# Row maxima in an attention kernel: a second pair on row halves ahead of the 32-column group

### What is the reference?

```python
x = z                                              # (1, 2048, 128) f32
x = x + 0.5 * ffn(layernorm(x))                    # silu(x wg) * (x wu), then wd; hidden 384
x = x + attn(layernorm(x))
x = x + 0.5 * ffn(layernorm(x))

def attn(z):                                       # 16 heads of 64
    q = z @ wq @ fcq_w + fcq_b                     # k and v likewise
    scores = einsum('bihd,bjhd->bhij', q, k) / 8
    out = einsum('bhij,bjhd->bihd', softmax(scores), v)
    return out.reshape(b, n, 1024) @ fco_w + fco_b
```

### Which lines change?

In a body with output products the slots hold other numbers of units. Before: one each behind the first two scores, the first two products and the third scores, one behind the fourth product, and a pair behind the group (remainders); a ninth unit goes behind the fourth scores. After: nothing behind the third scores, and two behind the fourth product. Two units in one slot are made as a pair on row halves. The units stay in the same order, and all other work keeps its place.

```diff
@@ -211,7 +211,8 @@
     units = units_of_double(cycle)
     room = {"fourth scores": len(units) > 8, "fourth product": 2, "remainders": 0}
     if products_due(cycle):
-        room = {"third product": 0, "fourth scores": len(units) > 8, "fourth product": 1, "remainders": 2}
+        room = {"third scores": 0, "third product": 0, "fourth scores": len(units) > 8, "fourth product": 2,
+                "remainders": 2}
     at = 0
     for slot in UNIT_SLOTS:
         n = int(room.get(slot, 1))
```

### What did one profiled run look like?

How to read it: one execution, slowest core, us unless ns; L and a number is a source line. 1 busy time by engine, 2 the same in 40 slices (tenths; PEclk the granted TensorE clock), 3 DMA queues, 4 the chain that set the end, 5 groups by cost and what they waited for, 6 DMA issues and landing times.

```text
span 224.8 us, 4321 instructions; the slowest of 8 cores (223.7 to 224.8 us)
## 1 busy us (share of the span) xinstructions
PE 211.9 (94%) x1525; PEld 111.4 (50%) x1525; DVE 158.8 (71%) x355; ACT 176.6 (79%) x241; POOL 158.9 (71%) x159
## 2 busy tenths in 40 slices
PE   7889989899899889999999999999999999799985
PEld 7647658457553334443444444344444443344574
DVE  2798975898699556676864966768586565989652
ACT  4258989786699787888979879897897989787711
POOL 6477978460789986999889899899988989000010
PEclk9999999999999999999999999999999999999999
DMA  6860001121100000000000000000000000000000
GB/s 145 241 211 4 1 1 33 25 65 35 24 8 8 0 0 1 3 0 3 1 2 3 1 0 3 0 4 5 0 1 0 3 1 0 3 1 4 0 0 23
DMA packets 12023, 4.85 MB, mean 22 GB/s; under 512 B 8673, under 2 KB 10978, under 8 KB 12002
## 3 DMA queue, kind: packets, MB, share of 16 engines
q1 hardware_dynamic: 12002, 4.58, 9.3%
HBM read 3.36 MB, written 0.13 MB: 16 GB/s over the span
## 4 chain that ended last, share of the span: by engine, by line
PE 43%; POOL 23%; issue 16%; DVE 6%; DMA 6%; ACT 3%; SPq 2%; POOLq 0%; DVEq 0%; ACTq 0%
POOL Pl L598 21%; PE banks L1461 6%; PE banks L1177 6%; PE banks L1370 5%; PE banks L1436 4%; PE banks L1371 4%; DMA X<-in_z 4%; PE banks L1170 4%; DVE pm L925 3%; PE banks L1252 2%; PE banks L1147 2%; PE banks L1281 1%; PE banks L1185 1%; PE banks L1399 1%; PE banks L1337 1%
## 5 line engine op out<-in xcount | busy, mean ns | idle before, releaser
L598 POOL TENSOR_TENSOR Pl<-work,Ph 128x1024 f16<-128x1024 f32 (+1 forms) x54 | 112.2, 2101 | 11.0 <-ACT work L806 10.8
L925 DVE TENSOR_REDUCE pm<-banks 128x1 f32<-128x512 f32 x128 | 83.6, 688 | 35.3 <-PE banks L1177 19.2
L795 ACT ACTIVATE Ph<-banks,scales 128x1024 f16<-128x1024 f32 x59 | 66.4, 1125 | 15.6 <-PE banks L1371 15.5
L806 ACT ACTIVATE work<-banks,scales 128x1024 f32<-128x1024 f32 x63 | 70.9, 1127 | 3.0 <-PE banks L1371 1.6
L1370 PE MATMUL banks<-QQ,KK 128*128 128x512 f16 x128 | 48.7, 381 | 3.4 <-DMA QL<-shift_parts 2.7
L1371 PE MATMUL banks<-QL,K 66*128 66x512 f16 x128 | 48.6, 380 | 0.0
L1177 PE MATMUL banks<-KK,QQ 128*128 128x512 f16 x104 | 38.0, 380 | 1.3 <-DMA QQ<-QQ 0.7
L1436 PE MATMUL banks<-Ph,TT 128*128 128x512 f16 x128 | 37.2, 378 | 0.0
L1461 PE MATMUL banks<-Pl,TT 128*32 128x512 f16 x256 | 31.0, 381 | 0.3 <-POOL Pl L598 0.3
L1464 PE MATMUL banks<-Ph,ones 128*32 128x512 f16 x128 | 30.9, 381 | 0.0
L1464 PE MATMUL banks<-Pl,ones 128*32 128x512 f16 x128 | 30.9, 381 | 0.0
(11 more groups left out here) (155 smaller groups left out, 293.9 us busy)
## 6 DMA issues: line engine op xcount, KB each, us to landing
X<-in_z SPq DMA_DIRECT2D x4, 256.0 KB, 5.5
fv_bv<-in_v_heads SPq DMA_DIRECT2D x1, 516.0 KB, 8.2
fo_u<-in_fco_rows SPq DMA_DIRECT2D x1, 512.0 KB
QQ<-QQ SPq DMA_DIRECT2D x16, 32.0 KB, 1.9
QL<-shift_parts SPq DMA_DIRECT2D x28, 0.5 KB, 2.1
moved_sums<-fo_u SPq DMA_DIRECT2D x28, 1.0 KB, 2.0
fk<-in_k_heads SPq DMA_DIRECT2D x1, 260.0 KB, 6.1
fq<-in_q_heads SPq DMA_DIRECT2D x1, 260.0 KB, 6.7
```

The costliest lines, as they stand in the source:

```text
L598: nc.gpsimd.tensor_tensor(Pl[:, t % RING, part], Pf[:, t % 2, part], Ph[:, t % RING, part], ALU.subtract).then_inc(lo_ready, 1)
L795: nc.scalar.activation(Ph[:, t % RING, :].rearrange("p (k q) -> p k q", k=KPS), scores, ACT.Exp, scale=scales[:, 2:3])
L806: nc.scalar.activation(Pf[:, t % 2, :].rearrange("p (k q) -> p k q", k=KPS), scores, ACT.Exp, scale=scales[:, 2:3]).then_inc(exp_done, 1)
L925: return nc.vector.reduce_max(pm[:, block_ % 2, tile, chunk:chunk + 1], full, AXX)
```

### What were the times without the change?

| what | value |
|---|---|
| median of 3 runs | 226.03 us (225.81 to 247.61) |
| the profiled execution | 226.56 us, span 224.8 us |
| PE busy | 211.9 us (94%) |
| ACT busy | 176.6 us (79%) |
| DVE busy | 158.8 us (71%) |
| POOL busy | 158.9 us (71%) |
| chain that ended last | PE 43%, POOL 23%, issue 16%, DVE 6% |
| units as single matmuls, L1177 | x104, 380 ns each |
| maxima, L925 on DVE | x128, 688 ns each |

### What was expected?

The prediction took TensorE to bound the bodies of four steps. Waits of 0.6 us in the nine-unit bodies less 0.4 us gained in four second-half bodies gave +0.2 us, 226.2 us, range 225.2 to 227.3.

### Did it help?

The kernel needs nearly the same time, 0.32% more.

The changed kernel takes 226.72 us against 225.99 us before (medians of 22 runs each), ratio 1.0032 with a 95% interval of 1.0019 to 1.0045: 0.7 us slower, inside the range given. The profiled execution took 228.14 us, its slowest core 226.3 us.

A forecast was written before the change was run, and what follows sets the result against it.

The forecast's parts named there:

- a body's own work shrinks by 0.11 us: Bodies with output products: TensorE's sum is 0.11 us less per body, over ten bodies at most 1.1 us.
- one more change of tiling: At the added pair in each body: entering or leaving row halves costs TensorE about 0.10 us per change.
- the passes follow each other without a gap: TensorE in the bodies: passes start 0.22 us apart without a gap, so TensorE bounds them.
- the idle time of GpSimd in each body: In each body ScalarE and GpSimd show idle time, given beside TensorE as the bound; no size given.
- the four second-half bodies gain 0.4 us in all: Four later bodies with a second half: the addition is early, some 0.1 us stays in each, 0.4 in all.
- the four first-half bodies break even: Bodies taking a block's first half: TensorE waits about 0.1 us for VectorE's addition, and the gain is gone.
- each nine-unit body waits 0.3 us for the bank of the ninth unit: First two such bodies: the pair waits about 0.3 us for the reduction of the single ahead, 0.6 for both.
- The sum: Whole kernel: 0.6 us of waits less 0.4 us of gain, +0.2 us, giving 226.2 us.

### Why was the prediction right, and which of its terms were off?

The main cause: a new pair on row halves saves a pass, but its second half has to wait for a job bank that VectorE has not emptied yet, and in five of the ten bodies this turns the saving into a loss. In the second body with nine units the second half starts 0.42 us after the first, and the body takes 9.97 us against 9.66; with the ninth unit moved one slot ahead, so that its bank is empty in time, the body fell to 9.56 us. In each of the four first-half bodies (eight units, and the first half of a block's output product) the wait turns a saving of 0.11 us into a loss of 0.07 (9.60 against 9.53). There VectorE empties the bank only after a DMA has brought the row sums, and without the wait for them those bodies took 9.42 us. This accounts for 0.3 to 0.4 us of the 0.73 between the medians.

1. The prediction said that TensorE bounds the bodies and that a body's own work shrinks by 0.11 us: two passes of 0.22 out, one in, and 0.10 for one more change of tiling. Confirmed for the work: 9.42 us in the first-half bodies where the wait was taken out, 0.11 below 9.53. It also said that the passes follow each other without a gap. In the first-half bodies of both kernels two product passes take 0.70 us up to the next unit, where 0.43 would do; that gap stands ahead of the slots that change, and the saving arrived in spite of it. And it took the idle time of GpSimd in each body as a sign that TensorE alone bounds them, which fails in the first nine-unit body (4). The Trainium skill says in "TensorEngine Tiling (Array Packing)", section "Key Properties", that a change of the tiling mode drains TensorE. The trace agrees: in the second-half body of the changed kernel the pair starts 0.53 us after the start of two product passes that take 0.43.

2. It said that the four second-half bodies gain 0.4 us in all. They gain 0.33 (0.08 each, 9.25 to 9.16); with the change there alone the stretch fell by 0.32 us. The pair waits for nothing in them: on core 2 both halves start at 120.39 us.

3. It said that the four first-half bodies break even, with a wait of 0.1 us. The wait was there, and larger: it is 0.15 us on cores 1, 3, 5 and 7 and 0.2 on the others (9.57 and 9.64 us against 9.42), so each body loses 0.07 us in the mean, 0.29 us in all. Two things were left out. TensorE starts 0.06 us after the addition has ended (111.17 to 111.23 us on core 2 of the changed kernel). And the rows that the prediction read were of a core with an early DMA: from the start of the copy of the row sums to their use it takes 4.56 us on that core of the kernel before, and 4.68 on core 2 of the changed kernel.

4. It said that each nine-unit body waits 0.3 us for the bank of the ninth unit, 0.6 in all, and took nothing off for the 0.11 us that the body's work shrinks by. In the second of them the wait is 0.42 us (101.14 to 101.56 on core 2 of the changed kernel), since VectorE's reduction ends 1.09 us after the unit's start, not 1.05, and TensorE starts 0.07 us later still; less the saving, the body loses 0.31. The two errors, 0.12 us of wait too little and 0.11 us of saving left out, cancelled. The first nine-unit body has the same gap in its pair and loses nothing: this is the step that failed. There the 32-column group ends by GpSimd's remainder, before as after, so TensorE only arrived late at a wait it had anyway. In the kernel before, on core 2, the remainder ended at 92.98 us and the seventh of the group's eight passes began at 93.03. Core 2 of the changed kernel in that body:

```profile
91.02 2.13 POOL L599 TENSOR_TENSOR Pl<-work,Ph 128x1024 f16<-128x1024 f32 x1
91.07 0.39 PE L1186 MATMUL banks<-KK,QQ 64*128 64x512 f16 x1
91.49 0.39 PE L1186 MATMUL banks<-K_below,QQ 64*128 64x512 f16 x1
...
93.21 0.10 PEld L1462 LDWEIGHTS banks<-Pl,TT 128*32 128x32 f16 x2 [0.42 <-POOL Pl L599]
```

The pair is split by 0.42 us, and the group's seventh pass still waits until GpSimd ends at 93.15.

5. The sum was +0.2 us, with 226.2 as the likeliest time. The bodies add 0.31 plus 0.29 less 0.33, 0.27 us in the mean of the cores (107.57 less 107.30), and 0.4 us on cores 0, 2, 4 and 6. Two errors, 0.3 us too much for the first nine-unit body and 0.3 too little for the first-half bodies, cancelled. That the sum was near what the bodies add is therefore partly luck, and the medians moved by 0.73 us, over three times the sum.

6. The medians differ by 0.73 us, which the bodies explain by 0.3 to 0.4. The rest is not settled. It does not lie ahead of the bodies in the profiled executions: on one chip the 32-column group of the first body began at 71.05 to 71.85 us on seven of eight cores with the change and at 71.22 to 72.72 without. The metric is the slowest of eight cores, and the prediction had no term for a core that is late now and then. Cores with a mean granted clock of 0.992 are not the reason, as 9 of 33 runs had one with the change and 22 of 69 without. But of the cores without such a clock 12 of 255 ended 1.0 us or more above the median with the change, and 2 of 527 without it. One way by which the new pair lets a core fall behind is shown: with the change in the eight-unit bodies only, the row sums came 0.5 us late once and the first-half body took 10.04 us, while in the kernel before they came 0.7 us late once and the body took its 9.53 us. Another is seen, and whether the new pairs cause it is open: a body in which TensorE waited for the DMA of the softmax shift (0.8 to 1.7 us more) was there in 3 of the 48 core traces of kernels with new pairs, two of them in the second profiled execution of the changed kernel (one of these cores came to the first body's group at 71.10 us, among the earliest, and ended at 225.6), and in none of the 16 of the kernel before.

### What carries over to other kernels?

Packing two small matmuls side by side pays only if both of their output banks are empty when TensorE comes to them: before moving a pair, list for each of its two banks which reader empties it last, and what that reader itself waits for. Here the better forms were to pair only in bodies whose bank is free early (the bodies' stretch 0.32 us shorter than before, a ratio of 0.9990 that the timed runs do not prove), or to keep a single unit at least one slot away from the pair that takes its bank. When a delay is added to a body, ask first whether another engine already ends that body: there a wait is free (the first nine-unit body), and one body further on the same wait cost 0.31 us net.

### What had not been expected of the hardware

The two halves of a pair do not wait for each other. On core 2 of the changed kernel the first started at 101.14 us and the second at 101.56, when its own bank came free, so a pair that waits for one bank costs more than the two single passes it replaced. With the change of tiling ahead of it the pair took 0.83 us up to the 32-column group (1.26 us from 100.62 to 101.88, less 0.43 for the product passes), where the single passes had taken 0.22 and 0.31 us. The Trainium skill says in "TensorEngine Tiling (Array Packing)", section "Key Properties", that tiles operate independently and may load weights and multiply in parallel. The trace agrees, in the sense that one half starts while the other is still held back.

The time in which the moved row sums arrive differs from core to core in a steady way. From the start of the copy to the use of the sums, in the four first-half bodies, two profiled executions of each kernel show 4.62 to 4.68 us on cores 0, 2, 4 and 6 and 4.56 to 4.61 on cores 1, 3, 5 and 7, but for one late arrival of 5.31 us on core 6 of the kernel before. With it goes the loss in the bodies, 0.4 us on the even cores and 0.05 to 0.17 on the odd ones.
